# Four attention layers, two images a core: the value products of layers 1 and 2, and the entries of the turns, placed anew

## What was changed

`mix1` is called for its first part at `i % 4 == 2` and for its second at `i % 4 == 3`, no longer for both at once. Image 2's last layer 1 product goes to a side bank of PSUM, its probabilities lie in `y` instead of the ring, and its eight chunks stand beside tiles 1 to 7 and no longer two by two beside tiles 0 to 3; the residuals and the next entry's first step follow (`MIX_STEPS` 15). The first score of the turn after image 2's layer 1 is issued at point 1 of the last tile and no longer at point 7. In the entries, the copy and split of q's parts stand behind q's projection and ahead of k's, the steps of the splits are five fewer, VectorE's copy of k stands ahead of its work on v, and the row maxima of image 1's layer 3 start 34 and no longer 30 points ahead of the turn's end.

```diff
@@ -131,7 +131,7 @@
 DENOM_STEPS = 15
-MIX_STEPS = 9
+MIX_STEPS = [9, 15]
 OUT_STEPS = 6
 SCALE_STEPS = 2
 FINISH_STEPS = 1 + DENOM_STEPS + SCALE_STEPS * 4 + OUT_STEPS
@@ -142,14 +142,14 @@
 GATE_STEPS = 6
 QK_STEPS = 2 * 4
 V_STEPS = 2 * 2
-WIDE_STEPS = 10
-SPLIT_STEPS = 14
+WIDE_STEPS = 5
+SPLIT_STEPS = 9
 LAND_STEPS = [0, 13, 13, 13]
 ENTER_STEPS = [
     NORM_STEPS + SILU_STEPS + QK_STEPS + V_STEPS,
-    MIX_STEPS + EXCITE_STEPS + QK_STEPS + WIDE_STEPS + LAND_STEPS[1],
+    MIX_STEPS[0] + EXCITE_STEPS + QK_STEPS + WIDE_STEPS + LAND_STEPS[1],
     GATE_STEPS + QK_STEPS + SPLIT_STEPS + LAND_STEPS[2] + AHEAD,
     FINISH_STEPS + NORM_STEPS + QK_STEPS + SPLIT_STEPS + LAND_STEPS[3] + AHEAD,
 ]
@@ -162,17 +162,19 @@
 POINTS = [8 * STEPS[0]] + [2 * n for n in STEPS[1:]]
-L0_START = 7
+L0_START = [7, 1]
 WARM_UP = dict(mean=2, var=7)
 FIRST_MIX = {5: range(0, 3), 6: range(3, 6), 7: range(6, 8)}
+HELD_MIX = {1: range(0, 2), 2: range(2, 3), 3: range(3, 4), 4: range(4, 5), 5: range(5, 6), 6: range(6, 7), 7: range(7, 8)}
+
 CROWDED = 2 * SLOTS - 1
-LATE_POINTS = [0, 30, AHEAD, AHEAD]
+LATE_POINTS = [0, 34, AHEAD, AHEAD]
 STRIP_ENTRIES = set(range(2 * SLOTS + 1, TURNS)) | {"finish0"}
@@ -268,7 +270,8 @@
                           for wide in (q_wide, k_wide))
         v_full = pair("v_full", [128, CH, C])
         v_pad = pair("v_pad", [128, CH, 8, 32])
-        y = pair("y", [128, QUADS * N])
+        y_all = sb("y_all", [128, SLOTS * QUADS * N])
+        y = [y_all[:, QUADS * N * s:QUADS * N * (s + 1)] for s in range(SLOTS)]
         row_max = pair("row_max", [128, 2 * ROW_TILES[2]])
@@ -282,6 +285,9 @@
         qp, kp = ({"h": high[:, 0:HALF].bitcast(BF16), "m": high[:, HALF:N].bitcast(BF16)} for high in (q_high, k_high))
         qp["l"], kp["l"] = (sb(f"{n}_low", [C, N], BF16) for n in "qk")
         ones = sb("ones", [2, 1, N], BF16)
+
+
+        held_rows = y_all[:, :].rearrange("p (i n) -> p i n", n=N)
         inv_rows = [qp["h"][0:12, :], kp["h"][0:12, :]]
@@ -362,6 +368,10 @@
             return {n: Tally(S[n], weight) for n, weight in EVENTS.items()}
+        def turned_home(s, i):
+
+            return held_rows[:, i - 4, :] if s == SLOTS - 1 and i >= 4 else probs[:, i, :]
+
         def lone(turn, i):
             return turn == CROWDED and i >= LONE_FROM
@@ -375,12 +385,13 @@
                 elif layer >= 2:
                     along = Alongside(enter(turn + 1), ENTER_STEPS[layer], points, AHEAD, LATE_POINTS[slot_layer(turn)[1]])
                 else:
-                    along = Alongside(enter(turn + 1), ENTER_STEPS[layer], points - SPARE_POINTS[slot_layer(turn)[1]])
+                    longer = MIX_STEPS[SLOTS - 1] - MIX_STEPS[0] if turn + 1 == CROWDED else 0
+                    along = Alongside(enter(turn + 1), ENTER_STEPS[layer] + longer, points - SPARE_POINTS[slot_layer(turn)[1]])
                 attention(turn, along)
-        max_at, spread_at = [], []
+        max_at, spread_at, held_mix = [], [], []
         side += [score_ps[1][:, half] for half in HALVES]
         beside_at = {(0, n): tile for n, tile in zip(PROJECTED, [score_ps[0][:, HALVES[0]], score_ps[0][:, HALVES[1]],
                                                                  score_ps[1][:, HALVES[0]], score_ps[1][:, HALVES[1]], *side[0:2]])}
...
@@ -567,7 +578,7 @@
                     yield from idle(SILU_STEPS)
                     yield from project(turn, 0, xn)
                 if layer == 1:
-                    yield from idle(MIX_STEPS)
+                    yield from idle(MIX_STEPS[s])
                     yield from idle(FC1_AT)
                     pe.wait_ge(S["pooled_ready"], t["pooled_ready"].next())
@@ -657,8 +668,8 @@
             def bank_free(c):
-                if c == 0 and mixes[0]:
-                    pe.wait_ge(S["mix_out"], t["mix_out"].value(mixes[0]))
+                if c == 0 and bank_mixes[0]:
+                    pe.wait_ge(S["mix_out"], t["mix_out"].value(bank_mixes[0]))
             def turn_rows(i, blocks):
@@ -676,13 +687,20 @@
                 if chunks[0] == 0:
                     pe.wait_ge(S["turned_out"], t["turned_out"].value(s * STEPS[0] + 4 * (u + 1)))
+                held = s == SLOTS - 1 and u == 1
+                if held and chunks[0] == 0:
+                    held_mix.append(take_side("mix_out", 2 * SLOTS, BESIDE_HOLD))
                 for c in chunks:
-                    bank_free(c)
-                    ins = pe.matmul(mix_ps[:, :], v_full[s][:, c, :], probs[:, 4 * u:4 * u + 4, chunk(c)], start=c == 0,
+                    if not held:
+                        bank_free(c)
+                    ins = pe.matmul((held_mix[0] if held else mix_ps)[:, :], v_full[s][:, c, :],
+                                    held_rows[:, :, chunk(c)] if held else probs[:, 4 * u:4 * u + 4, chunk(c)], start=c == 0,
                                     stop=c == CH - 1)
                 if chunks[-1] == CH - 1:
                     ins.then_inc(S["probs_used"], 4)
                     mixes[0] += 1
+                    if not held:
+                        bank_mixes[0] = mixes[0]
             def mix1(c, j):
...
@@ -783,7 +802,7 @@
                         if turn == CROWDED + 1 and i == 0 and j == 0:
                             call_in_tile()
                         scores(s, layer, i + 1, slot_layer(turn - 1)[1], (0, 1) if late else [j], alone=alone)
-                    elif turn < TURNS - 1 and last and j == (L0_START if layer == 0 else int(alone)):
+                    elif turn < TURNS - 1 and last and j == (L0_START[turn] if layer == 0 else int(alone)):
                         start(turn + 1, tile_0[0] + STEPS[layer])
                     if layer == 0:
                         if i and not last and j in (3, 5):
@@ -795,11 +814,10 @@
                         if last and j == 6:
                             turn_rows(i, range(CH))
                     elif layer == 1:
-                        if turn == SLOTS and i < 4 and j == 1:
-                            mix0(SLOTS - 1, 1, range(2 * i, 2 * i + 2))
-                        if i >= 6 and i % 4 == 2 and j == 1:
-                            for part in range(2):
-                                mix1(i // 4 - 1, part)
+                        if turn == SLOTS and i in HELD_MIX and j == 1:
+                            mix0(SLOTS - 1, 1, HELD_MIX[i])
+                        if i >= 6 and i % 4 >= 2 and j == 1:
+                            mix1(i // 4 - 1, i % 4 - 2)
                     if layer >= 2:
                         for m, tile in enumerate(tiles_at(point)):
                             entry.turn()
...
@@ -872,7 +891,7 @@
                 yield from idle(2)
                 sp.wait_ge(S["k_wide_low"], t["k_wide_low"].next())
                 stack_wide(k_wide[s], k[s][:, :], 1, "l")
-                yield from idle(WIDE_STEPS - 8)
+                yield from idle(WIDE_STEPS - 3)
             def stack(s, rows, name, part):
@@ -903,7 +922,7 @@
                 yield
                 sp.wait_ge(S["k_low"], t["k_low"].next())
                 stack(s, k_rows, "k", "l")
-                yield from idle(SPLIT_STEPS - 13)
+                yield from idle(SPLIT_STEPS - 8)
             def shift(s, layer, u):
@@ -961,17 +980,17 @@
                 if layer == 0:
                     yield from idle(ENTER_STEPS[0])
                 if layer == 1:
-                    yield from idle(MIX_STEPS + EXCITE_STEPS + QK_STEPS)
+                    yield from idle(MIX_STEPS[s] + EXCITE_STEPS + QK_STEPS - 5)
                     yield from wide_rows(s)
                     yield from idle(LAND_STEPS[1])
                 if layer == 2:
-                    yield from idle(GATE_STEPS + QK_STEPS)
+                    yield from idle(GATE_STEPS + QK_STEPS - 5)
                     yield from rows(s, 2)
                     yield from idle(LAND_STEPS[2])
                     yield from max_of_first_unit(s, 2)
                 if layer == 3:
                     yield from finish_mix(s)
-                    yield from idle(NORM_STEPS + QK_STEPS)
+                    yield from idle(NORM_STEPS + QK_STEPS - 5)
                     yield from rows(s, 3)
                     yield from idle(LAND_STEPS[3])
                     yield from max_of_first_unit(s, 3)
...
@@ -1131,6 +1150,13 @@
             def project(turn, s, layer):
                 for name in ("q", "k"):
+                    if name == "k" and layer:
+                        yield from idle(1)
+                        high = q_high if layer == 1 else qp["h"]
+                        act.wait_ge(S["beside_taken"], taken.value(USE[turn, "q1"]))
+                        act.activation(high[:, HALVES[0]], q[s][:, HALVES[0]], ACT.Copy)
+                        yield
+                        act.activation(high[:, HALVES[1]], q[s][:, HALVES[1]], ACT.Copy).then_inc(S["q_wide_high" if layer == 1 else "q_high"], 1)
                     dst = q[s] if name == "q" else k[s]
```

(69 more changed lines are left out.)

## What the kernel has to compute

```python
# layer 1: one head of 128 channels
out = silu(group_norm(x)); q, k, v = Wq out, Wk out, Wv out
x = Wo (softmax(q^T k * 128**-0.5) v) + x
# layer 2: four heads of 32 channels
p = x.mean(positions); f = fc2(relu(fc1(p)))
x = x * sigmoid(f) + x
o[h, :, m] = sum_n v[h, :, n] * softmax_m(q[h]^T k[h] * 32**-0.5)[n, m]
x = o * sigmoid(gate(o)) + o
# layer 3: eight heads of 16 channels
x = x + Wo softmax(Q K^T / 4) V
# layer 4: eight heads of 16 channels, on the normalised x
x = x + proj(softmax(q k / 4) v)
```

## The kernel as it stood

| | before |
|---|---|
| median of 3 runs, us | 660.63 (658.37 to 711.61) |
| profiled execution, its own time, us | 660.55 |
| span of its slowest core, us | 658.8 (cores 653.4 to 658.8) |
| mean granted TensorE clock of the cores | 0.964 to 0.971 |
| TensorE matmuls busy, us | 592.8 (90%) |
| VectorE busy, us | 500.8 (76%) |
| ScalarE busy, us | 424.2 (64%) |
| GpSimd busy, us | 75.9 (12%) |

### Profiler output for the unedited kernel

How to read it: one execution, slowest core, us unless ns; L and a number is a source line. 1 busy time by engine, 2 the same in 40 slices (tenths; PEclk the granted TensorE clock), 3 DMA queues, 4 the chain that set the end, 5 groups by cost and what they waited for, 6 DMA issues and landing times.

```text
span 658.8 us, 15230 instructions; the slowest of 8 cores (653.4 to 658.8 us)
## 1 busy us (share of the span) xinstructions
PE 592.8 (90%) x6529; PEld 247.2 (38%) x6529; DVE 500.8 (76%) x915; ACT 424.2 (64%) x546; POOL 75.9 (12%) x82
## 2 busy tenths in 40 slices
PE   5889899887877778999999999999999999999996
PEld 4545455342332222453343334343334333343322
DVE  3463455678686995889999887999987999999571
ACT  3465455577793334787777668777757776677582
POOL 3000030021060000022000303200301400002000
PEclk9999999698996777999999999999999999999999
DMA  5000042015071000025000002600000800000000
GB/s 161 0 1 0 1 164 92 0 65 191 1 159 36 1 1 1 2 69 130 2 2 5 5 1 56 141 3 4 5 1 11 185 2 2 7 3 2 14 20 33
DMA packets 12551, 26.08 MB, mean 40 GB/s; under 512 B 2980, under 2 KB 3236, under 8 KB 12356
## 3 DMA queue, kind: packets, MB, share of 16 engines
q1 hardware_dynamic: 12196, 25.04, 14.1%
q10 hardware_dynamic: 288, 0.08, 0.1%
HBM read 2.65 MB, written 1.05 MB: 6 GB/s over the span
## 4 chain that ended last, share of the span: by engine, by line
PE 67%; DVE 16%; issue 7%; ACT 5%; POOL 3%; DMA 2%; ACTq 0%; DVEq 0%; POOLq 0%
PE side_ps L435 19%; PE mix_ps L710 14%; PE score_ps L435 14%; DVE row_max L1464 8%; PE mix_ps L681 4%; PE side_ps L440 4%; DVE probs L1597 2%; PE score_ps L646 2%; PE score_ps L642 2%; PE mix_ps L699 2%; PE side_ps L699 2%; ACT probs L1288 2%; PE side_ps L671 1%; DMA k_wide<-k_low 1%; ACT probs L1282 1%
## 5 line engine op out<-in xcount | busy, mean ns | idle before, releaser
L1464 DVE TENSOR_REDUCE row_max<-side_ps 128x1 f32<-128x512 f32 x489 | 306.9, 681 | 40.2 <-PE side_ps L435 36.9
L1288 ACT ACTIVATE probs<-score_ps 128x1024 f32<-128x1024 f32 x256 | 249.6, 1021 | 88.2 <-PE score_ps L435 87.8
L435 PE MATMUL side_ps<-k_wide,q_wide 96*32 96x512 bf16 x1956 | 195.1, 387 | 12.0 <-DVE row_max L1464 6.3
L435 PE MATMUL score_ps<-q_wide,k_wide 98*32 98x512 bf16 x2048 | 178.7, 380 | 3.1 <-ACT probs L1288 2.8
L1282 ACT ACTIVATE probs<-probs,row_shift 128x1024 f32<-128x1024 f32 x80 | 91.5, 1145 | 69.6 <-DVE probs L1597 69.5
L710 PE MATMUL mix_ps<-probs,v_pad 128*32 128x512 f32 x1024 | 132.5, 592 | 0.8 <-ACT probs L1288 0.8
L1597 DVE TENSOR_SCALAR_CACHE_REDUCE probs<-score_ps 128x1024 f32<-128x1024 f32 x80 | 96.4, 1217 | 32.9 <-PE score_ps L646 20.5
L435 PEld LDWEIGHTS side_ps<-k_wide,q_wide 96*32 96x32 bf16 x1956 | 53.3, 96 | 115.9 <-DVE row_max L1464 50.2
L435 PEld LDWEIGHTS score_ps<-q_wide,k_wide 98*32 98x32 bf16 x2048 | 56.6, 97 | 81.6 <-issue 34.2
L646 PE MATMUL score_ps<-k_wide,q_wide 128*128 128x512 f32 x128 | 56.8, 532 | 18.5 <-DVE probs L1597 18.5
L646 PEld LDWEIGHTS score_ps<-k_wide,q_wide 128*128 128x128 f32 x128 | 23.5, 213 | 49.4 <-DVE probs L1597 36.8
(11 more groups left out here) (159 smaller groups left out, 449.8 us busy)
## 6 DMA issues: line engine op xcount, KB each, us to landing
q_wide<-q_high SPq DMA_DIRECT2D x20, 256.0 KB
k_wide<-k_high SPq DMA_DIRECT2D x20, 256.0 KB
q_wide<-q_high SPq DMA_DIRECT2D x4, 512.0 KB
k_wide<-k_high SPq DMA_DIRECT2D x4, 512.0 KB
q_wide<-q SPq DMA_DIRECT2D x4, 512.0 KB
k_wide<-k SPq DMA_DIRECT2D x4, 512.0 KB
weights_sb<-weights SPq DMA_DIRECT2D x1, 1168.0 KB, 10.0
x_in<-x SPq DMA_DIRECT2D x2, 512.0 KB, 5.8
```

The source lines that it names most:

```text
L435: ins = pe.matmul(tile[rows, :], left[:, rows], right, start=start, stop=stop, tile_position=(0, 32 * strip))
L1288: act.activation(probs[:, n % RING, :], score_ps[n % 2][:, :], ACT.Exp, scale=SCALE[layer]).then_inc(S["probs_ready"], 1)
L1464: vec.tensor_reduce(row_max[s][:, i:i + 1], tile[:, :], AX.X, ALU.max).then_inc(S["max_taken"], 1)
```

## A guess before measuring

The prediction placed the effect between about 100 and 257 us, where TensorE isn't full. Five gains of 1.0, 1.5, 1.0, 3.5 and 1.0 us sum to 8.0, from 660.6 to 652.6 us, range 645 to 659.5.

## Measured

New time over old: 1.0072, so slower.

The changed kernel took 664.96 us in the median of 17 runs, the kernel before 660.63 us in as many on the same chips. Five of each were slow, with a die of cores at a lower clock or a time over 1.5% above the fastest, and don't count. The ratio of the other 12 is 1.0072 with a 95% interval of 1.0045 to 1.0099: about 4.8 us slower (3.0 to 6.5), within the 2% bound. In three of the 12 (670.17, 670.76 and 670.82 us) two neighbouring cores had a granted clock of 0.93 to 0.94; the 12 of the kernel before are all under 662 us. The nine fastest of the changed kernel lie between 661.10 and 664.96 us, 663.0 in the mean against 660.2 before: by them the change costs 2.8 us, a ratio of 1.004.

A forecast was written before the change was run, and what follows sets the result against it.

The forecast's parts named there:

- the term that was counted as a gain of 1.0 us: Fifth term: q's parts, k's low part and row maxima earlier; 1.0 us counted of the 2.78 us wait at 201.57 us.
- Halves, counted at 3.5 us: Fourth term, layer 2 value products: a half delays two tiles by 0.86 us, partly hidden; 0.25 us for each of 14.
- the 0.3 us that a tile was to hide: In the fourth term: each of two tiles delayed by a half can hide about 0.3 us behind the 1.15 us tile.
- The prediction's strongest way to the other side: Second halves free the ring one tile later, VectorE waits, TensorE's clock stays lower: about 3 us more than halves give, 662 us.
- Side bank, waits and half clock at the start of layer 2, counted at 2.5 us: Second and third terms: waits around 118.03 us mostly given back, 1.5 us; half clock behind them later or shorter, 1.0 us.
- the first score at 1.0 us: First term: next turn's first score issued six points earlier, into TensorE's 1.21 us wait at 103.3 us; gives 1.0 us.

## Review

### Why the prediction was wrong

Forecast were 652.6 us, 8.0 us faster than before, with a range of 645 to 659.5; measured were 664.96 us, a ratio of 1.0072 (1.0045 to 1.0099), or 1.004 by the nine fastest of the 12 runs. Of the five terms of the sum one had the wrong sign; the other four, 7.0 us together, were worth about 1.2 us (0.1 to 2.2), the ratio 0.9982 of the change without its new entries.

- **The main cause is the entries (the work that prepares the next turn beside the current one), the term that was counted as a gain of 1.0 us.** With the new entries alone the kernel took 663.79 us against 659.91 (ratio 1.0048, 1.0029 to 1.0067), and with the entries alone taken out of the change it took 659.14 us (0.9982, 0.9966 to 0.9998). The step that failed was to count only the wait that an earlier start of q's parts and of the row maxima ends (2.78 us for k's low part, which did go) and to put at nothing what the earlier steps hold up: above all VectorE's copy of k, which now stands right behind ScalarE's work on k. VectorE waited 10.0 us for ScalarE's k in the changed kernel, 0.4 us in the kernel before, and 5.7 us with the new order alone, the counts and the maxima as before. That kernel was only 1.0 us slower by its medians (ratio 1.0025, 1.0001 to 1.0048), so the order isn't the whole loss. The maxima are a second way to lose: begun 34 instead of 30 points before the end of the turn in the kernel before, and nothing else changed, they cost 5.6 us (665.65 us against 660.09, ratio 1.0095, 1.0065 to 1.0125). There the 41 steps ahead of them had 30 points instead of 34; in the changed kernel 36 steps had 30, about as many to a point as before. With the new entries and 30 points the ratio was 1.0023 (1.0009 to 1.0037), which doesn't stand clear of the 1.0048 with 34.
- **How it costs time.** Every engine works in order, and an entry's step that comes too early blocks the row of tiles. In the changed kernel VectorE stood 2.62 us before its copy of k, which ScalarE had not evicted yet, and the row operation behind it began 4.96 us after the last one instead of 1.33. With the 34 points alone, two more of GpSimd's subtractions stood ahead of the scaled values and TensorE waited 2.95 us for them instead of 1.07. In both kernels the clock then fell from the 2.4 to the 1.2 GHz level and eight matmuls took 1.94 us instead of 1.06; before, this happened there on two cores of eight. From the 38th to the 42nd layer 2 tile, around that wait for k, the changed kernel took 10.1 us for 7.2. That is the larger part of the 4.0 us that the median core loses from the 32nd to the 48th tile (35.4 us after the change, 31.4 before); of these it gains 2.6 back by the 64th. Moving one placement didn't give the time back: with VectorE's copy of k moved three steps later the wait at that tile went, but the kernel took 668.31 us, and with ScalarE's copies of q put behind k again it took 672.38 us. The layer 1 turns became 1.5 us longer as well, 78.9 us for 77.4; they did so in every kernel with the fewer steps in the splits, and not in the one with the new order and the old counts (77.6 us).
- **Halves, counted at 3.5 us, 0.25 for each of 14 products.** The halves alone gave 1.7 us by their ratio, 0.9974 (0.9950 to 0.9998, so 0.1 to 3.3 us). The direction was right, but not for the reason given. The 0.25 us was assumed, and so was the 0.3 us that a tile was to hide. The half that hides behind a tile was reckoned without the ring of eight tiles, which only a second half frees, and that half now stands a tile later. The waits of VectorE's row operations, which were to shrink, changed only their name: from 20.5 us for scores to 15.5 us for a second half and 6.4 for scores with the halves alone, and to 17.4 and 6.9 us in the changed kernel. Undisturbed, four tiles took 5.98 us instead of 5.71. The halves alone gained at the end of image 2's turn, 53.4 us for 55.5 from the 48th to the 64th tile, where the row operations had waited only 1.0 us for scores. Why they gained there is open; that the sign came out right is in part luck.
- **The prediction's strongest way to the other side** was this freeing of the ring, with a loss of 3 us more than the halves give. The waits came, the loss did not; the time was slower for another reason, and that the measured time lies near the 662 us named there is luck.
- **Side bank, waits and half clock at the start of layer 2, counted at 2.5 us, and the first score at 1.0 us.** Up to the eighth layer 2 tile the gain was there, and larger: it begins 16.37 us after the last layer 1 tile, for 21.26 before, and the first of them 6.70 us after, for 7.52. But the first score, which was to fill TensorE's wait of 1.21 us before eight transposes of the last layer 1 tile, stands behind that wait, which is still 1.20 us. By the 13th tile 1.0 us of that is left (29.74 for 30.70). The residual and the gain of the next entry come later now; TensorE waits for the pooled mean, and runs its next products at half clock. Timeline of TensorE in the changed kernel:

```profile
106.08 0.63 PE L682 MATMUL side_ps<-weights_sb,probs 128*128 128x128 f32 x4 [1.20 <-ACT y_all L1275]
106.47 0.71 PE L657 MATMUL score_ps<-k_wide,q_wide 128*128 128x512 f32 x2
...
124.95 0.73 PE L657 MATMUL score_ps<-k_wide,q_wide 128*128 128x512 f32 x2 [0.79 <-DVE probs L1606]
127.08 0.27 PE L586 MATMUL side_ps<-pooled,weights_sb 128*32 128x1 f32 x2 [1.39 <-DVE pooled L1543]
127.28 1.22 PE L657 MATMUL score_ps<-k_wide,q_wide 128*128 128x512 f32 x2
128.43 1.94 PE L717 MATMUL mix_ps<-probs,v_scaled 128*32 128x512 f32 x8
```

  The waits moved from 118 to 125 us and the drop of the clock with them. With side bank, first score and halves the kernel was at 0.9982 of before, with halves alone at 0.9974, so this part was worth nothing that can be measured.
- **Right** was that layers 3 and 4 would not change: from the first to the last of their value products the median core takes 383.1 us, 383.4 before. But that nothing would change ahead of 100 us was wrong, as the layer 1 turns show.

Shown are the entries as the cause, what the 34 points cost in the kernel before, and that VectorE's wait for k comes with the new order. Open is how the loss divides within the new entries: the order, the counts and the points don't add up (1.0025, 1.0023 and 1.0095 alone or in part, 1.0048 together), since each shifts which steps fall beside which tile.

### What to carry to other kernels

Where helper work is dealt out by counts beside a stream of tiles, a start that is moved ahead can be paid for by everything in front of it: before counting the wait that goes, list for each in-order engine which of the stream's instructions will stand behind the helper's waits. Look at GpSimd too, even at 12% busy, when it makes an operand that TensorE needs in every fourth tile. A wait of 2.95 us on TensorE instead of 1.07 cost more than itself here (91.3 us for 86.9 from the 32nd to the 64th tile, median core), as the matmuls behind it ran at half clock; and moving the one instruction that waits may only hand the wait to its neighbour, so test the spacing as well as the place.

### What the runs showed of the hardware

- In 5 of the 17 runs of the changed kernel two neighbouring cores alone (0 and 1, 2 and 3, or 6 and 7) showed a granted clock of 0.93 to 0.94 and spans of 665 to 671 us while the other six were at 0.96 or more. None of the 17 runs of the kernel before lay between 662 and 690 us, but in two of 24 others of it two neighbouring cores did the same (674.63 and 680.14 us, clocks of 0.92 to 0.93), so the change isn't needed for it. Why two cores of four do so, and whether the change makes it likelier, wasn't tested.
- The same waits kept the clock on one core and not on another. In the kernel before TensorE waited 0.86, 0.41 and 1.08 us in a row on core 0 and its next eight matmuls took 1.06 us; on core 3 it waited 0.87, 0.41 and 1.07 us and they took 1.94 us.
- VectorE's second copy of k, 128x1024 to bf16, took between 0.68 and 1.64 us in one execution. The three long ones (1.45, 1.45 and 1.64 us) began inside one of GpSimd's subtractions, the one of 0.68 us while GpSimd was idle. The view of this tile in the changed kernel (min, median and max in ns):

```profile
L1408 DVE CAST k_high<-k x4: 684/1448/1637, 191.0 to 512.9; 128x1024 bf16<-128x1024 f32 x4
```

  The Trainium skill, "SBUF — State Buffer", section "SBUF: two separate sides", says that VectorE in some modes and GpSimd hold a shared pair of ports by turns for a whole instruction, so that the other stands. The trace agrees as far as it goes: the copy that began at 190.97 us, inside a subtraction of GpSimd, took 1.64 us.
